# Extra bytes between the rows of the experts' ring and between the blocks of x1's two parts in SBUF

## The diff under test

The two parts of x1 get 32 elements (128 bytes) of room at their end, and block b of them now begins b * 8 bytes later than before. The slots of hid_hi and hid_lo are 16 bytes further apart, so slot i begins i * 16 bytes later. With the longer tensors, what is placed behind x1_hi in SBUF moves by 128 bytes, what is behind x1_lo by 256, and what is behind hid_hi by 384. The weights' tensors, the instructions, their order, their sizes and their waits stay as they are. `row(b)` takes the place of `tok(b)` (`bass.ds(b * BLK, BLK)`) wherever x1_hi and x1_lo are written or read.

```diff
@@ -47,6 +47,9 @@
 LAG = 2
 PAD = E * (NB - 1)
 HALF = BLK // 2
+X_STAGGER = 2
+X_ROOM = 32
+HID_STAGGER = 4
 EPS = 1e-8
 XSCALE = float(C) ** -0.5
 FAR = -3.0e38
@@ -122,8 +125,8 @@
         xy = sb("xy", [C, N])
         partial = sb("partial", [C, N])
         x1 = sb("x1", [C, N])
-        x1_hi = sb("x1_hi", [C, N], F32R)
-        x1_lo = sb("x1_lo", [C, N], F32R)
+        x1_hi = sb("x1_hi", [C, N + X_ROOM], F32R)
+        x1_lo = sb("x1_lo", [C, N + X_ROOM], F32R)
 
         cond_rows = sb("cond_rows", [2 * NB * E, BPB])
         full_logit = sb("full_logit", [128, TILES, E])
@@ -143,8 +146,8 @@
 
         activated = sb("activated", [C, ARING, BLK])
         hidden = sb("hidden", [C, RING, BLK])
-        hid_hi = sb("hid_hi", [C, RING, BLK], F32R)
-        hid_lo = sb("hid_lo", [C, RING, BLK], F32R)
+        hid_hi = sb("hid_hi", [C, RING, BLK + HID_STAGGER], F32R)[:, :, 0:BLK]
+        hid_lo = sb("hid_lo", [C, RING, BLK + HID_STAGGER], F32R)[:, :, 0:BLK]
         zeros = hid_lo[:, RING - 1, 0:HALF]
         result = xy
 
@@ -208,6 +211,10 @@
 
         def tok(b):
             return bass.ds(b * BLK, BLK)
+
+        def row(b):
+
+            return bass.ds(b * (BLK + X_STAGGER), BLK)
 
         def in_dram(pieces, i):
 
@@ -303,7 +310,7 @@
                     up_high(2, 4 * C, 4 * C)
                 elif n < NB:
                     act.wait_ge(x1_done, n + 2)
-                    copy(x1_hi[:, tok(n)], x1[:, tok(n)]).then_inc(x1_hi_done, 1)
+                    copy(x1_hi[:, row(n)], x1[:, tok(n)]).then_inc(x1_hi_done, 1)
                 if n >= 1:
                     high((n - 1) % RING, n - 1)
                 if n == 2:
@@ -546,7 +553,7 @@
                 nc.gpsimd.tensor_copy(table[:, PAD:PAD + E], router_w).then_inc(router_hi_done, 1)
             for b in range(1, NB):
                 pool.wait_ge(x1_hi_done, b + 2)
-                sub(x1_lo[:, tok(b)], x1[:, tok(b)], x1_hi[:, tok(b)]).then_inc(x1_lo_pool, 1)
+                sub(x1_lo[:, row(b)], x1[:, tok(b)], x1_hi[:, row(b)]).then_inc(x1_lo_pool, 1)
                 if b == 2:
                     pool.wait_ge(down_hi_s, 1)
                     sub(down_lo[:, 0:SD], down_w[:, 0:SD], down_hi[:, 0:SD]).then_inc(down_lo_s, 1)
@@ -636,12 +643,12 @@
                                 last.then_inc(ready, 1)
                     return
                 three_passes(up_ps[:, 2 * (n % 2), :], up_hi[:, w1], up_lo[:, w1],
-                             x1_hi[:, tok(b)], x1_lo[:, tok(b)],
+                             x1_hi[:, row(b)], x1_lo[:, row(b)],
                              up_lo_pieces=j + 1 if b == 0 else 0).then_inc(pre_ready, 1)
                 if n >= 2:
                     pe.wait_ge(hidden_done, n - 1)
                 three_passes(up_ps[:, 2 * (n % 2) + 1, :], up_hi[:, w3], up_lo[:, w3],
-                             x1_hi[:, tok(b)], x1_lo[:, tok(b)]).then_inc(mul_ready, 1)
+                             x1_hi[:, row(b)], x1_lo[:, row(b)]).then_inc(mul_ready, 1)
 
             def down(out, weights, buf, first, last):
 
@@ -672,8 +679,8 @@
                     pe.wait_ge(router_split, 1)
                     pe.wait_ge(x1_done, 4)
                 window = bass.ds(PAD - E * b, 128)
-                nc.tensor.matmul(logit_rows_ps, router_both[:, window], x1_hi[:, tok(b)], start=b == 0, stop=False)
-                last = nc.tensor.matmul(logit_rows_ps, router_hi[:, window], x1_lo[:, tok(b)],
+                nc.tensor.matmul(logit_rows_ps, router_both[:, window], x1_hi[:, row(b)], start=b == 0, stop=False)
+                last = nc.tensor.matmul(logit_rows_ps, router_hi[:, window], x1_lo[:, row(b)],
                                         start=False, stop=b == NB - 1)
                 if b == NB - 1:
                     last.then_inc(logit_mm, 1)
@@ -730,7 +737,7 @@
                 else:
                     pe.wait_ge(lo_dve, NS - POOL_LOWS + lows_on_dve(m - 6))
                 three_passes(routed_ps[m % 6], up_hi[:, w1], up_lo[:, w1],
-                             x1_hi[:, tok(b)], x1_lo[:, tok(b)]).then_inc(pre_ready, 1)
+                             x1_hi[:, row(b)], x1_lo[:, row(b)]).then_inc(pre_ready, 1)
 
             def wait_routed_low(b, e):
                 if e in POOL_EXPERTS:
```

## The program it belongs to

```python
# layer 0: a modulated, demodulated linear layer
ys = cond * 128 ** -0.5
d = rsqrt(einsum('bi,io->bo', ys * ys, w0 * w0) + 1e-8)
x = x + einsum('bsi,io->bso', x * ys[:, None, :], w0) * d[:, None, :]      # this is x1

# layer 1: 2 shared experts (hidden 256, gated), 8 routed experts (hidden 128, top 2)
for e in range(2):
    h = silu(x_flat @ s_w1[e].T) * (x_flat @ s_w3[e].T)
    shared_out += h @ s_w2[e].T
shared_out /= 2
s = sigmoid(concat([x_flat, t_flat], -1) @ W_router.T)
_, topk_idx = top_k(s + router_bias, 2)
gates_full = ...                       # the two chosen scores over their sum, zero elsewhere
for e in range(8):
    h = gelu(x_flat @ r_w1[e].T)       # exact gelu
    routed_out += h @ r_w2[e].T * gates_full[:, e:e + 1]
x = x + (shared_out + routed_out) / 4
```

## The kernel as it stood

| what | value |
|---|---|
| median of 3 timed runs | 96.66 us (96.28 to 96.76) |
| the profiled execution, its own time | 96.4 us |
| the span of its trace | 93.9 us |
| TensorE matmul (PE) busy | 89.4 us, 95% of the span, 419 instructions |
| TensorE weight load (PEld) busy | 73.0 us, 78% |
| VectorE (DVE) / ScalarE (ACT) / GpSimd (POOL) busy | 72.3 / 67.5 / 43.7 us |
| granted clock of TensorE | 1.0 over the whole span |

### Its profile

One profiled execution on the slowest core, in us unless ns is written; L12 is line 12 of the kernel. 1 busy time (PEld: TensorE's weight loads), 2 busy tenths in 40 slices (PEclk: granted clock), 3 DMA queues, 4 the chain that ended last, 5 costly groups with the idle time before them and its releaser, 6 DMA issues.

```text
span 93.9 us, 1336 instructions
## 1 busy us (share of the span) xinstructions
PE 89.4 (95%) x419; PEld 73.0 (78%) x419; DVE 72.3 (77%) x129; ACT 67.5 (72%) x120; POOL 43.7 (47%) x47
## 2 busy tenths in 40 slices
PE   4997999999999999999999999999999999999980
PEld 4986666888788877888888888888888888888970
DVE  1377699999639999974699969699696996789740
ACT  2664679796798649749978887787787788779600
POOL 3136999925007999784131541505505235225500
PEclk9999999999999999999999999999999999999999
DMA  2979900000000000139996866667566665600203
GB/s 45 221 256 366 381 37 0 0 0 7 0 0 0 3 0 0 31 126 332 318 295 138 214 215 187 198 193 194 195 186 194 189 200 188 249 0 0 112 0 112
DMA packets 7397, 12.64 MB, mean 135 GB/s; under 512 B 960, under 2 KB 1984, under 8 KB 7392
## 3 DMA queue, kind: packets, MB, share of 16 engines
q1 hardware_dynamic: 6960, 12.24, 42.0%
q10 hardware_dynamic: 432, 0.33, 1.1%
HBM read 11.45 MB, written 1.11 MB: 134 GB/s over the span
## 4 chain that ended last, share of the span: by engine, by line
PE 93%; DVE 3%; issue 0%; DVEq 0%
PE up_ps L580 13%; PE up_ps L584 12%; PE up_ps L581 12%; PE acc_ps L584 10%; PE acc_ps L581 10%; PE acc_ps L580 10%; PE acc_ps L592 4%; PE misc_ps L584 3%; PE misc_ps L580 3%; PE misc_ps L581 3%; PE acc_ps L757 2%; PE acc_ps L761 2%; PE acc_ps L758 2%; PE misc_ps L587 2%; PE misc_ps L675 1%; PE misc_ps L676 1%
## 5 line engine op out<-in xcount | busy, mean ns | idle before, releaser
L511 POOL TENSOR_TENSOR hid_lo<-hidden,hid_hi 128x512 fp32r<-128x512 f32 x20 | 25.9, 1298 | 38.9 <-ACT hid_hi L271 38.9
L580 PE MATMUL up_ps<-x_hi,up_hi 128*128 128x512 f32 x50 | 21.1, 423 | 0.0
L584 PE MATMUL up_ps<-x_hi,up_lo 128*128 128x512 f32 x50 | 19.8, 397 | 0.0
L581 PE MATMUL up_ps<-x_lo,up_hi 128*128 128x512 f32 x50 | 19.6, 392 | 0.0
L271 ACT ACTIVATE hid_hi<-hidden 128x512 fp32r<-128x512 f32 x28 | 17.5, 624 | 2.5 <-DVE hidden L352 2.5
L584 PE MATMUL acc_ps<-hid_hi,down_lo 128*128 128x512 f32 x40 | 15.8, 394 | 0.0
L581 PE MATMUL acc_ps<-hid_lo,down_hi 128*128 128x512 f32 x40 | 15.7, 392 | 0.0
L580 PE MATMUL acc_ps<-hid_hi,down_hi 128*128 128x512 f32 x40 | 15.6, 390 | 0.0
L339 ACT ACTIVATE up_ps<-up_ps 128x512 f32<-128x512 f32 x20 | 11.6, 582 | 5.5 <-PE up_ps L584 5.5
L352 DVE TENSOR_TENSOR hidden<-activated,up_ps 128x512 f32<-128x512 f32 x16 | 10.9, 681 | 3.6 <-ACT activated L301 2.3
L301 ACT ACTIVATE activated<-up_ps 128x512 f32<-128x512 f32 x16 | 9.5, 593 | 5.5 <-PE up_ps L584 4.0
(11 more groups left out here) (112 smaller groups left out, 148.9 us busy)
## 6 DMA issues: line engine op xcount, KB each, us to landing
gate_wide<-gate_dram SPq DMA_DIRECT2D x32, 256.0 KB, 3.7
x<-x_blocks SPq DMA_DIRECT2D x3, 256.0 KB, 4.5
out_blocks<-xy SPq DMA_DIRECT2D x3, 256.0 KB, 3.4
up_w<-w_up_routed SPq DMA_DIRECT2D x1, 512.0 KB, 6.1
down_w<-w_down_routed SPq DMA_DIRECT2D x1, 512.0 KB, 6.8
x<-x_halves SPq DMA_DIRECT2D x2, 128.0 KB, 2.6
up_w<-w_up_shared SPq DMA_DIRECT2D x1, 256.0 KB, 4.6
down_w<-w_down_shared SPq DMA_DIRECT2D x1, 256.0 KB, 5.2
```

The lines of the kernel that those rows point to most:

```text
L511: return nc.gpsimd.tensor_tensor(out, full, upper, ALU.subtract)
L580: nc.tensor.matmul(out, w_hi, v_hi, start=first, stop=False)
L581: nc.tensor.matmul(out, w_hi, v_lo, start=False, stop=False)
L584: return nc.tensor.matmul(out, w_lo, v_hi, start=False, stop=last)
```

## Forecast, written ahead of the run

The prediction took TensorE to bound the kernel almost from end to end, at 93% of the last chain. With 314 passes times nothing and no added cost on the path, it forecast 96.5 us, range 93.4 to 97.2.

## Measured

The kernel now needs 0.89% more time.

| what | before | after |
|---|---|---|
| median of the timed runs | 96.52 us (96.14 to 96.76, 14 runs) | 97.38 us (96.81 to 97.75, 14 runs) |
| ratio to before, 95% interval | | 1.0089 (1.0067 to 1.0111) |
| span of the profiled execution | 93.9 us | 94.8 us |

The kernel is 0.9% slower, some 0.86 us. Its page still has TensorE at 95% of the span, and the other engines do the same work in almost the same time. First the busy line of the page after, then TensorE's timeline (start us, duration us) at places that answer to the earlier trace rows.

The account below looks back on a forecast made before the run.

Parts of the forecast that it names:

- TensorE bounds the kernel from end to end: Whole kernel: 93% of the chain that ended last is TensorE's work, almost from end to end.
- the change acts through its pace alone: All matmuls: no instruction or wait is removed, so only SBUF places read at the same time can change their pace.
- 5.3 us of loss, 0.017 us on each of 314 passes: Full passes: 0.23 us against 0.213 at full clock; 5.3 us on the path if all of it came from meeting reads.
- this loss does not answer to the distance: Matmul passes: the loss is the same wherever distances can be compared, so changing the distance does not mend it.
- 314 passes times nothing: Sum over the full passes: no gain from the new distances, and no cost on other engines reaching the path.
- three grounds: Equal pace across experts, slots, x1 and ring; the router's same 0.23 us; warm-up matmuls also 7% above 0.213 us.
- the equal 0.23 us of all experts, slots and blocks: Experts' passes: slots and experts do not differ, nor ring from x1, taken as no effect of distance.
- the ring's, x1's and the router's passes: Router weights in small odd-sized tensors, windows 32 bytes apart: same 0.23 us as experts' passes; ring and x1 alike.
- the warm-up matmuls: Warm-up, weights and stream the same ring bytes: 1.60 us for 7, 0.229 each, 7% above 0.213 at 1.2 GHz.
- half of the 0.017 us might go away: Full passes: distances finer than 32 bytes matter, 2.7 us won on 314, 94.0 us; faster by over 0.5%: 0.33.
- a few cycles more per pass: Rows 8 or 16 bytes off alignment: 314 times 0.004 us, 1.3 us slower; chance of slower by over 0.5%: 0.17.

## Afterwards

### Why the prediction was wrong

**What slowed the kernel.** The placement of the streamed rows in SBUF changes the pace of TensorE's float32r passes, and none of the placements that ran was better than the old one. Before, a pass of 512 columns in the routed stage took 0.2300 us on the mean, a half pass of 256 columns 0.1133. After the change they took 0.2322 and 0.1185, and from layer 0's first full pass to the last pass TensorE needed 82.15 us in place of 81.46. That 0.69 us is most of the measured 0.86 us (97.38 against 96.52; the ratio's interval, 1.0067 to 1.0111, has it at its lower end). That the distances do it, and nothing else of the edit, is shown by three kernels: with everything moved by 160 bytes together the stretch took 81.47 us; with unequal gaps of 512 bytes it took 81.46; with only the lower parts of x1 and of the ring moved, by 128 bytes within the 512 of a weight slice, it took 81.83, and the kernel 0.41% longer (0.18% to 0.64%).

**That TensorE bounds the kernel from end to end, and that the change acts through its pace alone** held. In the 81.46 and 82.15 us TensorE waited for nobody, and in both profiles its work is 93% of the chain that ended last and VectorE's 3%. The clock is no rival for the slower half passes: the granted clock is 1.0 in both profiles up to 93 us, behind TensorE's last pass. What the other 0.2 us of the two profiled executions came from, ahead of that stretch, was not tested: there VectorE's first x1_lo took longer in the one after.

**That 5.3 us of loss, 0.017 us on each of 314 passes, might be there to win** was put as a bound. None of the ten other layouts that ran brought the mean routed pass under 0.2300 us. The Trainium skill, page TensorE: Matmul & The Clock Gate, section Step-by-step: what each phase is for, has 215.7 ns for one pass of 512 columns behind another; the float32r passes of this trace stay at 230. What the other 14 ns are, no run here shows.

**That this loss does not answer to the distance, so that a new distance changes nothing** is the step that failed, and it carried the forecast of 96.5 us. Its sum had 314 passes times nothing, and the term measured 0.0022 us a pass on the 144 routed ones. None of its three grounds bears it:

- It read the equal 0.23 us of all experts, slots and blocks as passes at many distances. They were not: weight slices are 512 bytes, slots and blocks 2048, and a kernel with gaps of 512 bytes has just the old pace, so those distances were one and the same as far as TensorE goes.
- It read the ring's, x1's and the router's passes as equal from neighbouring rows with steps of 0.01 us, while the effect is 0.002 us on a full pass (the router's pair reads 0.23 after the change too, 16.51 to 16.74). The profile before, grouped by kind, has mean recorded times from 388 to 398 ns: x1's three passes 392, 388 and 398, the ring's 390, 392 and 394. With all streamed tensors 128 bytes further from the weights the two sets of times changed places, x1's to 390, 392 and 394 and the ring's to 392, 388 and 398. So the distance is felt pass by pass, and was in the kernel before.
- It took the warm-up matmuls, whose weights and stream are the same bytes, as 7% over 0.213 us, from 1.60 us for 7. That stretch of the chain is not seven times their pace. The second of the seven starts at 4.13 us and the last, five later, at 5.19 (rows below), so they follow each other at 0.21 us: the loss of 7% is not there. (256 columns in 0.21 us is the pace of the lower clock, 1.2 GHz, though the profile's granted clock has 1.0 there.)

```profile
4.13 0.63 PE L592 MATMUL acc_ps<-hid_lo 128*128 128x256 f32 x2
...
5.19 0.41 PE L592 MATMUL acc_ps<-hid_lo 128*128 128x256 f32 x1
```

**That half of the 0.017 us might go away, for 94.0 us,** was named as the strongest way to the other side. The sign was wrong. The better candidate was the one behind it, a few cycles more per pass, 1.3 us in all. Its size was of the right order (0.004 us on each of 314 full passes, against 0.0022 on the 144 routed ones), but it left out the 48 half passes, of which the last 33 alone gave 0.17 of the 0.69 us, and its reason, rows that begin off their old alignment, is not what is needed: steps and shifts by multiples of 64 bytes, which leave every row as it was towards multiples of 32, made the kernel 0.56% slower (0.30% to 0.81%), and 128 bytes of room without any steps 0.53% slower (0.26% to 0.79%).

**How the loss divides.** The steps of 16 bytes in the ring, with upper and lower parts alike, made 0.72% (0.46% to 0.97%), the tensors moved by the 128 bytes of room alone 0.53%, both and x1's steps together 0.89%. The parts don't add: 0.54 and 0.38 us of the stretch by themselves, 0.69 together. What x1's steps of 8 bytes cost by themselves no run shows: the kernel with them and a dense ring was 0.42% slower, but its x1_lo and its ring lay elsewhere too. Whether 16 bytes cost more than 64 is inside the intervals.

**What stays open.** The runs show that the distances count and that multiples of 512 bytes don't, not what meets inside the chip. The same page of the Trainium skill, in the same section, says that TensorE has two independent read ports to SBUF, one for the streamed operand and one for the weights. Here the mean pass still went from 0.2300 to 0.2322 us by placement alone; ports that wait on each other somewhere behind would fit, and so would a state left by the pass before, and the runs don't tell these apart. Multiples of 256 may not count either: a ring 256 bytes further, on top of lower parts moved by 128, changed nothing (33.28 us for the 144 routed passes both times). A rule for a good distance does not come out: with all streams 128 bytes further from the weights the full passes kept their mean, as x1's and the ring's traded their times, and the half passes lost (33 in 3.89 us, before 3.74).

### What to carry to other kernels

TensorE is busy all the time in this kernel, and where the operands lie in SBUF was worth up to 0.9%. The best pace came with slots, blocks and the two parts of a split operand at equal distances modulo the weight slice; that alone is not enough, as the half passes lost when all streams moved together against the weights. Look at any edit that lengthens a tensor as an edit of all tensors behind it. Judge the pace from the time of a hundred passes, or from the mean time of a group in ns, not from two rows. Before reading "the same at all distances" out of a profile, check whether the distances differ in the low bits at all, and build a control that moves everything together.

### What the runs showed of the hardware that was not expected

- Tensors' distances in SBUF change the pace of float32r passes: 0.2300 to 0.2322 us for 512 columns, 0.1133 to 0.1185 for 256, with instructions and clock unchanged. Moving everything by 160 bytes, or tensors by multiples of 512, changes nothing.
- The passes of a round differ by up to 10 ns by what they read, in the kernel before too (mean recorded times of 388 to 398 ns). With all streams moved by 128 bytes x1's and the ring's passes traded their times, and the six of a round kept their sum of 1.38 us.
- The half passes are the more sensitive: 0.14 to 0.18 us on the last 33 in the layouts that lost (3.74 us before), 4% to 5%, against 0.5% to 0.9% on 144 full ones (33.12 us before).
